# Gathers left out by pairs of slots, biases as three bf16 rows, and the first projection in pairs of tiles, in a graph network kernel

### What does this kernel compute?

```python
def _transformer_conv(h, src, dst, Wq, bq, Wk, bk, Wv, bv, Ws, bs, Wbeta):
    q = (h @ Wq.T + bq)[dst].reshape(-1, HEADS, D_HEAD)
    k = (h @ Wk.T + bk)[src].reshape(-1, HEADS, D_HEAD)
    v = (h @ Wv.T + bv)[src].reshape(-1, HEADS, D_HEAD)
    alpha = jnp.sum(q * k, axis=-1) / float(np.sqrt(D_HEAD))
    # softmax over the edges of each target node
    out = jax.ops.segment_sum((a[:, :, None] * v).reshape(-1, f), dst, num_segments=n)
    x_r = h @ Ws.T + bs
    beta = jax.nn.sigmoid(jnp.concatenate([out, x_r, out - x_r], axis=-1) @ Wbeta.T)
    return beta * x_r + (1.0 - beta) * out

h = jax.nn.gelu(x @ Wi.T + bi, approximate=False)          # 64 -> 128 features
for i in range(4):
    res = h
    h = _layer_norm(_transformer_conv(h, ...) + res, ln_g[i], ln_b[i])
    h = jax.nn.gelu(h @ W1[i].T + b1[i], approximate=False) @ W2[i].T + b2[i] + h
return h @ Wo.T + bo
```

### What was edited?

Three things. The slots of a chunk are gathered in pairs: slots 0 and 1 always, and each further pair only if its first id, of the tile's first node, is not the dummy (`has_pair`, in nested conditions on GpSimd and on SyncE, which counts what has to land). The fp32 biases are split once, on VectorE, into three bf16 values whose sum is the bias, held in three partitions; the bias matmul becomes one bf16 matmul with K=3. And the first projection (64 input features) turns two tiles in one transpose, five tiles in three, and multiplies each half with a copy of `wi` that lies in the same partitions.

```diff
-        def has_upper(eng, g, u, whole):
-            middle = eng.value_load(ids[0:1, u, CH // 2:CH // 2 + 1], min_val=0, max_val=DUMMY)
-            return (DUMMY - middle) * GMAX + whole > g
+        def has_pair(eng, g, u, s, whole):
+            first_id = eng.value_load(ids[0:1, u, s:s + 1], min_val=0, max_val=DUMMY)
+            return (DUMMY - first_id) * GMAX + whole > g
...
 # SyncE, pass_on
-                        sp.reg_add(landed[u], landed[u], 16 * (CH // 2))
-                        with sp.If(has_upper(sp, g, u, whole)):
-                            sp.reg_add(landed[u], landed[u], 16 * (CH // 2))
+                        sp.reg_add(landed[u], landed[u], 32)
+                        with sp.If(has_pair(sp, g, u, 2, whole)):
+                            sp.reg_add(landed[u], landed[u], 32)
+                            with sp.If(has_pair(sp, g, u, 4, whole)):
+                                sp.reg_add(landed[u], landed[u], 32)
+                                with sp.If(has_pair(sp, g, u, 6, whole)):
+                                    sp.reg_add(landed[u], landed[u], 32)
                         wait_count(sp, rows_ld[u], landed[u])
...
 # GpSimd
+            def gather_pair(u, first, rows_ld, table, rows):
+                for s in (first, first + 1):
+                    pool.indirect_dma_start(rows[:, u, s, :], None, table,
+                                            bass.IndirectOffsetOnAxis(ap=ids[:, u, s:s + 1], axis=0)).then_inc(rows_ld[u], 16)
+                pool.reg_add(landed[u], landed[u], 32)
...
-                        for s in range(CH // 2):
-                            pool.indirect_dma_start(...)
-                        pool.reg_add(landed[u], landed[u], 16 * (CH // 2))
-                        with pool.If(has_upper(pool, g + u, u, whole)):
-                            for s in range(CH // 2, CH):
-                                pool.indirect_dma_start(...)
-                            pool.reg_add(landed[u], landed[u], 16 * (CH - CH // 2))
+                        gather_pair(u, 0, rows_ld, table, rows)
+                        with pool.If(has_pair(pool, g + u, u, 2, whole)):
+                            gather_pair(u, 2, rows_ld, table, rows)
+                            with pool.If(has_pair(pool, g + u, u, 4, whole)):
+                                gather_pair(u, 4, rows_ld, table, rows)
+                                with pool.If(has_pair(pool, g + u, u, 6, whole)):
+                                    gather_pair(u, 6, rows_ld, table, rows)
...
 # VectorE, between the records' ranks and the load of posn
+            nc.vector.memset(ones_rows[:, :], 1.0)
+            nc.vector.memset(bias_rows[0:1, :], 0.0)
+            nc.vector.memset(bias_mid, 0.0)
+            nc.vector.memset(bias_low, 0.0)
+            dve.wait_ge(S["w_ld"], W_LOADS)
+            dve.drain()
+            for level, split in enumerate((bias_rows[0:1, :], bias_mid, bias_low)):
+                pieces = ((split[:, 0:LT * 4 * HID + D], bias_f), (split[:, b2_at:], b2_f))
+                for rounded, rest in pieces:
+                    nc.vector.tensor_copy(rounded, rest)
+                dve.drain()
+                if level < 2:
+                    for rounded, rest in pieces:
+                        nc.vector.tensor_tensor(rest, rest, rounded, ALU.subtract)
+                    dve.drain()
+            dve.drain().then_inc(S["bias_split"], 1)
...
 # SyncE, after the load of posn
+            sp.wait_ge(S["bias_split"], 1)
+            sp.dma_start(bias_rows[1:2, :], bias_mid).then_inc(S["bias_ld"], 16)
+            sp.dma_start(bias_rows[2:3, :], bias_low).then_inc(S["bias_ld"], 16)
...
 # TensorE, project and outer
-                nc.tensor.matmul(p_wide[bank][:, :], ones_row[:, :], bqkvs_row[:, bass.ds(layer, 1), :], start=True, stop=False)
+                nc.tensor.matmul(p_wide[bank][:, :], ones_rows[:, :], bqkvs_rows[:, bass.ds(layer, 1), :], start=True, stop=False)
...
-                nc.tensor.matmul(column(i), ones_row[:, :], b2_row[:, bass.ds(layer, 1), :], start=True, stop=False)
+                nc.tensor.matmul(column(i), ones_rows[:, :], b2_rows[:, bass.ds(layer, 1), :], start=True, stop=False)
...
 # TensorE, first_products; ScalarE copies each turned pair in one piece
-                for i in range(G):
-                    if i >= 2:
-                        wait_count(pe, S["xT_ready"], j * G + (i - 1))
-                    turn(i, y, i % 2, "x1_ready", j + 1, "x1_turned", rows=D)
-                for i in range(G):
-                    wait_count(pe, S["xT_ready"], j * G + (i + 1))
-                    nc.tensor.matmul(column(i), h1T[0:D, i * P:(i + 1) * P], wi[:, :], start=True, stop=True).then_inc(S["hi_done"], 1)
+                wait_count(pe, S["x1_ready"], j + 1)
+                for k in range(XP):
+                    rows = min(2, G - 2 * k) * D
+                    if k >= 2:
+                        wait_count(pe, S["xT_ready"], j * XP + (k - 1))
+                    nc.tensor.transpose(p_turn[k % 2][0:rows, 0:P], x_pairs[:, k * P:k * P + rows], ident[:, :]).then_inc(S["x1_turned"], 1)
+                for i in range(G):
+                    if i % 2 == 0:
+                        wait_count(pe, S["xT_ready"], j * XP + (i // 2 + 1))
+                    at = i % 2 * D
+                    nc.tensor.matmul(column(i), h1T[at:at + D, i // 2 * P:(i // 2 + 1) * P], wi[at:at + D, :], start=True, stop=True).then_inc(S["hi_done"], 1)
```

More of the change, by code:

```diff
@@ L58, in build @@
     LAG = G + 2
+    XP = -(-G // 2)
     RESULTS = ((0, T - G), (T - G, T))
@@ L66, in build @@
     DB = Q // 4
-    W_LOADS = 16 * (2 + LT + 2 + 1 + 6 + 2)
+    W_LOADS = 16 * (2 + LT + 2 + 1 + 6 + 3)
     ctx = ExitStack()
@@ L169, in build @@
         floors = sb("floors", [P, LS])
-        wi = sb("wi", [D, HID])
+        wi = sb("wi", [2 * D, HID])
         wqkvs = sb("wqkvs", [P, LT + 1, 4 * HID])
@@ L176, in build @@
         bi_bc = sb("bi_bc", [P, HID])
-        ones_row = sb("ones_row", [1, P])
-        bqkvs_row = sb("bqkvs_row", [1, LT + 1, 4 * HID])
-        b2_row = sb("b2_row", [1, LT, HID])
+        ones_rows = sb("ones_rows", [3, P], BF16)
+        bias_w = (LT + 1) * 4 * HID + LT * HID
+        b2_at = (LT + 1) * 4 * HID
+        bias_rows = sb("bias_rows", [3, bias_w], BF16)
+        bqkvs_rows = bias_rows[:, 0:b2_at].rearrange("a (l n) -> a l n", l=LT + 1)
+        b2_rows = bias_rows[:, b2_at:].rearrange("a (l n) -> a l n", l=LT)
         wbeta_bc = sb("wbeta_bc", [P, LT, 3 * HID])
@@ L204, in build @@
         rstd = sb("rstd", [P, T])
+        x_pairs = y[:, :, :].rearrange("p i f -> p (i f)")[:, 0:G * D]
         h1 = sb("h1", [P, G, HID])
@@ L211, in build @@
         triw = sb("triw", [P, G, 3 * HID])
+        bias_f = turned_work[0:1, 0:LT * 4 * HID + D]
+        b2_f = wv[0:1, :, :, :].rearrange("a v s w -> a (v s w)")[:, 0:LT * HID]
+        bias_mid = tri[0:1, :, :, :].rearrange("a i c f -> a (i c f)").bitcast(BF16)[:, 0:bias_w]
+        bias_low = triw[0:1, :, :].rearrange("a i f -> a (i f)").bitcast(BF16)[:, 0:bias_w]
         NC = G
@@ L265, in build @@
             lists_ready lists_st halves_ready halves_turned halvesT_ready hot2_ready hot2_used next_ld src_i_ld
-            disorder_ready s_hot s_turned s_copied s_product s_placed s_stored cq_ready xnat_ld x3_ready big_done""".split()
+            bias_split bias_ld disorder_ready s_hot s_turned s_copied s_product s_placed s_stored cq_ready xnat_ld x3_ready big_done""".split()
         S = {n: sem(n) for n in names}
@@ L336, in _ @@
                 sp.dma_start(w2[:, layer, :, :], t_in["w2t"][layer].rearrange("(c k) n -> k c n", k=P)).then_inc(S["w_ld"], 16)
-            sp.dma_start(wi[:, :], t_in["wi"]).then_inc(S["w_ld"], 16)
+            for at in (0, D):
+                sp.dma_start(wi[at:at + D, :], t_in["wi"]).then_inc(S["w_ld"], 16)
             sp.dma_start(b1_row[:, :], t_in["b1"].rearrange("l (c k) -> (l c) k", k=P)).then_inc(S["w_ld"], 16)
@@ L341, in _ @@
                 sp.dma_start(tile[:, :, :].rearrange("p l n -> p (l n)"), flat.partition_broadcast(P)).then_inc(S["w_ld"], 16)
-            for tile, name in ((bqkvs_row[:, 0:LT, :], "bqkvs"), (b2_row[:, :, :], "b2")):
-                sp.dma_start(tile, t_in[name].rearrange("(a l) n -> a l n", a=1)).then_inc(S["w_ld"], 16)
-            sp.dma_start(bqkvs_row[:, LT, 0:D], t_in["bo"]).then_inc(S["w_ld"], 16)
+            for tile, name in ((bias_f[:, 0:LT * 4 * HID], "bqkvs"), (b2_f, "b2")):
+                sp.dma_start(tile, t_in[name].rearrange("(a l) n -> a (l n)", a=1)).then_inc(S["w_ld"], 16)
+            sp.dma_start(bias_f[:, LT * 4 * HID:], t_in["bo"]).then_inc(S["w_ld"], 16)
             sp.dma_start(bi_bc[:, :], t_in["bi"].partition_broadcast(P)).then_inc(S["w_ld"], 16)
@@ L512, in gather @@
                         wait_count(pool, ids_ld[u], 16 * k + 16)
-                        for s in range(CH // 2):
```

(28 more changed lines are left out.)

### What did one profiled run look like?

How to read it: one execution, slowest core, us unless ns; L and a number is a source line. 1 busy time by engine, 2 the same in 40 slices (tenths; PEclk the granted TensorE clock), 3 DMA queues, 4 the chain that set the end, 5 groups by cost and what they waited for, 6 DMA issues and landing times.

```text
span 6206.0 us, 87889 instructions
## 1 busy us (share of the span) xinstructions
PE 3233.9 (52%) x16088; PEld 2755.2 (44%) x16089; DVE 3150.5 (51%) x5715; ACT 1212.5 (20%) x2564; POOL 3613.8 (58%) x3778
## 2 busy tenths in 40 slices
PE   5016967754455556443555573445555634455555
PEld 5016967424344444243444452344444434444443
DVE  4523533225566555355566643555566345665563
ACT  0002300111122222111222231112222211122222
POOL 0210011047777776577777756777777477777773
PEclk9999999656666666555766666666767655676666
DMA  1002255134444443444444424444444244444431
GB/s 54 6 8 56 75 186 201 55 71 109 107 109 106 107 108 85 82 108 107 109 107 107 107 73 95 108 107 108 107 107 107 65 103 108 107 107 107 107 104 27
DMA packets 290837, 592.20 MB, mean 95 GB/s; under 512 B 150027, under 2 KB 152489, under 8 KB 282710
## 3 DMA queue, kind: packets, MB, share of 16 engines
q0 software_dynamic: 178608, 493.68, 31.5%
q1 hardware_dynamic: 112062, 97.08, 5.3%
HBM read 552.21 MB, written 39.48 MB: 95 GB/s over the span
## 4 chain that ended last, share of the span: by engine, by line
POOL 37%; issue 26%; PE 14%; DMA 7%; DVE 6%; POOLq 4%; DVEq 3%; SPq 2%; ACT 1%; ACTq 0%
POOL pool_a L514 20%; POOL pool_a L519 16%; PE psum L1316 4%; DMA pool_a<-kvtab,ids 3%; POOLq L299 2%; DMA ids<-slot_ids 2%; PE psum L1386 2%; PE psum L1385 2%; PE psum L1336 2%; PE psum L1275 1%; DVE pool_a L639 1%; POOLq L517 1%; PE psum L1422 1%; SPq L418 1%; DVE score L899 1%
## 5 line engine op out<-in xcount | busy, mean ns | idle before, releaser
L1422 PE MATMUL psum<-wv,ident 128*128 x8352 | 1818.3, 403 | 2192.4 <-DVE wv L918 2175.4
L1422 PEld LDWEIGHTS psum<-wv,ident 128*128 128x128 f32 x8352 | 1708.9, 301 | 2348.5 <-issue 2348.5
L514 POOL DMA_INDIRECT pool_a<-kvtab,ids x1856 | 1786.1, 962 | 629.5 <-issue 596.6
L519 POOL DMA_INDIRECT pool_a<-kvtab,ids x1664 | 1579.9, 949 | 506.8 <-issue 496.8
L893 DVE TENSOR_TENSOR prod<-pool_a,psum 128x1024 f32<-128x1024 f32 x464 | 566.3, 1220 | 1337.4 <-SPq L379 1229.2
L1169 ACT ACT_TABLE_LOAD x384 | 492.7, 1283 | 1969.3 <-DVE delta L903 1877.3
L913 DVE TENSOR_TENSOR wv<-pool_a,psum 128x1088 f32 x464 | 597.4, 1288 | 170.1 <-issue 170.1
L899 DVE TENSOR_REDUCE score<-prod 128x1088 f32 x464 | 597.5, 1288 | 103.9 <-issue 103.9
L532 POOL DMA_INDIRECT xtab<-pool_b,posn x50 | 47.9, 959 | 625.3 <-DVEq L699 619.4
L532 POOL DMA_INDIRECT kvtab<-pool_b,posn x100 | 102.4, 1024 | 458.4 <-ACTq L1137 420.5
L1169 ACT ACTIVATE expo<-delta x464 | 121.9, 263 | 760.4 <-DVE delta L903 756.2
(11 more groups left out here) (206 smaller groups left out, 3276.7 us busy)
## 6 DMA issues: line engine op xcount, KB each, us to landing
pool_a<-kvtab,ids POOLq DMA_INDIRECT x3520
arena<-counts SPq DMA_DIRECT2D x60, 800.0 KB
counts<-pool_b SPq DMA_DIRECT2D x52, 400.0 KB
pool_a<-counts SPq DMA_DIRECT2D x15, 800.0 KB
ids<-slot_ids SPq DMA_DIRECT2D x464, 4.0 KB, 2.3
pool_a<-xtab SPq DMA_DIRECT2D x3, 800.0 KB
slot_ids<-pool_b SPq DMA_DIRECT2D x116, 4.0 KB, 1.4
pool_a<-natural SPq DMA_DIRECT2D x1, 1600.0 KB, 6.3
```

The lines of the kernel that those rows point to most:

```text
L514: pool.indirect_dma_start(rows[:, u, s, :], None, table, bass.IndirectOffsetOnAxis(ap=ids[:, u, s:s + 1], axis=0)).then_inc(rows_ld[u], 16)
L519: pool.indirect_dma_start(rows[:, u, s, :], None, table, bass.IndirectOffsetOnAxis(ap=ids[:, u, s:s + 1], axis=0)).then_inc(rows_ld[u], 16)
L1422: mm = nc.tensor.matmul(p_acc[:, 0:HEADS * VW], ident[:, :], wv[:, bass.ds(g % 2, 1), s, :], start=(s == 0), stop=(s == CH))
```

### How long did it take before?

| | before |
|---|---|
| median of 3 runs | 6221.97 us (6216.57 to 6232.68) |
| profiled execution, its own time | 6207.87 us |
| its span in the trace | 6206.0 us |
| granted TensorE clock, mean | 0.709 of full |
| GpSimd busy | 3613.8 us (58%), 3778 instructions |
| TensorE matmul busy | 3233.9 us (52%) |
| VectorE busy | 3150.5 us (51%) |
| ScalarE busy | 1212.5 us (20%) |
| chain that ended last | GpSimd 37%, issue 26%, TensorE 14%, DMA 7%, VectorE 6% |

### What did the forecast say?

GpSimd's gathers were taken to pace the gather stages, TensorE the first projections. Savings of 115 (gathers) + 38 (first projections' biases) + 4 (pairs of turns) + 52 (tails) = 209 us gave 6013 us, range 5960 to 6080.

### What happened to the run time?

The kernel now needs 3.3% less time.

| | before | after |
|---|---|---|
| median | 6223.68 us (6216.57 to 6232.68) | 6016.6 us (6015.61 to 6022.93) |
| ratio, 95% interval | | 0.9669 (0.9652 to 0.9685) |
| span of the profiled execution | 6206.0 us | 6014.5 us |
| gathers of key and value rows | 3520 | 3432 |
| granted TensorE clock, mean | 0.709 | 0.72 |

The four runs of before are those of the comparison. The medians lie 207 us apart, the two profiled executions 191.5 us: the profiled one of before was 16 us shorter than its median.

What follows compares the result with a forecast made beforehand.

Steps and rivals of the forecast that it cites:

- a condition hides behind a gather: Gather stages, GpSimd: a condition is worked out behind a running gather, the step keeping the same 1.25 us.
- shorter bias matmuls shorten the stretches that TensorE paces: First projections and tails: bias matmul from 2.00 us as fp32 to about 0.48 as bf16, 1.5 saved.
- what a gather left out gives back: Gather stages: 1.25 us for each gather left out, 135 us in all, 115 after waits for slot lists and landing rows.
- the first projection by pairs: First projections, TensorE: pairs of turns give 4 us.
- two more conditions per chunk at 0.5 us each: Rival, GpSimd: 928 further conditions don't hide behind gathers, 464 us, time about 6475 us; chance of slower 0.05.
- How many gathers go: Gather stages: about 27 of the gathers per layer left out, 108 in all, from last chunks and a padding chunk.
- The first projections: Before the gathers, TensorE sets the pace: 38 of the bias line's 50 us go, and pairs of turns give 4.
- The tails: Tail of each layer: 13 of the two bias lines' 17.5 us go, 52 us over four layers.
- The split of the biases: Preparation, VectorE: some 20 us of splitting lies where VectorE waits for the records and costs nothing.

### Why was the prediction right, and which of its terms were not?

The prediction was a sum of 209 us and a time of 6013 us; the measured medians are 6223.68 and 6016.6 us, ratio 0.9669 (0.9652 to 0.9685). Direction and total hold, and so do two parts of the mechanism: a condition hides behind a gather, and shorter bias matmuls shorten the stretches that TensorE paces. A third part failed, what a gather left out gives back, and the rise of the clock was left out. Three of the terms were off, and that they cancelled was luck.

**What made the kernel faster, by parts.** Each part alone: the pairs of slots took 6139.2 us, the bf16 biases 6106.94 us, the first projection by pairs 6194.25 us, against 6212.06 us in those comparisons. That is 73, 105 and 18 us. The biases are the largest part, and the main cause of the gain: a projection's bias matmul takes 0.37 to 0.60 us as bf16 with K=3 where it took 2.0 us as fp32 with K=1, all 125 of them 54.2 us in place of 199.8, and in the first projections and the tails TensorE sets the pace.

**A condition costs GpSimd nothing.** This was the step on which a slower kernel hung: two more conditions per chunk at 0.5 us each would have been 464 us. The 392 chunks that still have eight slots take 10.19 us after and 10.18 us before, with three conditions in place of one. Right.

**How many gathers go.** Forecast: about 27 a layer, from half of the 25 last chunks and a padding chunk. It was 22: five chunks from four to two slots and six from eight to six, and no padding chunk (the 116 chunks of a layer are all real). Too high by a fifth, about 25 us of the 135 us from which the forecast started.

**What a gather left out gives back.** Forecast: 115 us, nearly the full 1.25 us for each. Measured: 59.5 us for 88 gathers. This is the step that failed (each gather left out was to give back nearly its 1.25 us), and the failure has an exact place. The 24 chunks cut from eight to six slots went from 240.1 to 180.0 us, all of it. The 20 cut from four to two went from 117.4 to 113.9 us, 3.5 us for 40 gathers. Before GpSimd can gather a chunk, SyncE has to fetch the chunk's slot list (the ids of the rows), and SyncE waits for the rows of the chunk two back before it does. Where the rows came last, the list was issued 3.2 us after that chunk's last gather began, and GpSimd started 3.0 to 4.3 us later: a chunk in between, which starts 1.25 us after that gather, has to last 5.0 to 6.2 us to hide it. Four slots (5 us) nearly do, two (2.5 us) don't: at the first such chunk GpSimd stood idle for 4.02 us. With slots 2 and 3 gathered always, 40 gathers more, the kernel took 6006.59 us, no longer than after, and these chunks took 5.70 us. The wait for rows is not the only one: VectorE has to finish the chunk four back too, since the list goes into its buffer. In the kernel after, the rows came last at 13 of the 20 lists behind two-slot chunks and VectorE, 0.2 to 0.8 us behind them, at 7. Two things stay unshown: why VectorE is late at these chunks, and whether more buffers would help.

With the list fetched before the wait for the rows the kernel took 5972.49 us, 44 us less. By the profiles, only 20 us of that lay behind two-slot chunks, where 8 of the 20 waits vanished and the other 12 ended with VectorE; 35.6 us came from the wait for the ninth chunk's list in each layer, which the kernel before had as well and the forecast did not see. The rows for the short chunks had been there before: the chain named waits for slot lists with 2% of the span, and short chunks already took 5.05 to 5.87 us.

**The first projections.** Forecast: 42 us. The first gather came 54.5 us earlier, with 5 us lost on the way. The bias line's share of the chain fell from 50 to 11 us, 39 us where 38 were forecast; one bias matmul took 0.60 us at the lower clock where 0.48 had been estimated. What was left out is the clock: the weights' matmul, unchanged, fell from 50 to 39 us on the chain, as the granted clock rose from 0.50 (all of it at the lower of the two levels, 1.2 of 2.4 GHz) to 0.67. With the biases alone it rose to 0.63, with the first projection alone it stayed at 0.50. And the first projection by pairs, forecast at 4 us, brought the first gather 9.7 us forward by itself.

**The tails.** Forecast: 52 us. Measured: 77.4 us; with the biases alone 60.3 us and with the pairs of slots alone 7.6 us. Here too the clock rose, from 0.62 to 0.76 in the first tail and in the others from between 0.60 and 0.62 to between 0.68 and 0.72, which no term had. How much of the 25 us too few is the clock was not measured: with the biases alone the first tail had 0.66. (A tail from the last gather on was 95 to 97 us before, the last one 125; the forecast's 118 us began with some 22 us of gathers.)

**The split of the biases.** Forecast: hidden, at no cost. VectorE was indeed waiting then, but its copies and subtractions slowed five of GpSimd's stores from 0.96 to between 1.61 and 2.45 us, and these are on the path: 5 us. The Trainium skill ("SBUF — State Buffer", section "SBUF: two separate sides") says that GpSimd can't write the descriptors of its DMAs while VectorE runs an operation that holds the port pair the two share. The trace agrees: each of the five long stores overlaps one of VectorE's operations of 1.25 or 2.35 us and ends 0.82 to 0.84 us after it, as if it had waited for its end; three memsets of 1.34 us lengthened none.

So the forecast of 115 us for the pairs of slots was 55 us too high, and those of 42 and 52 us together 38 us too low, with the 5 us of the split inside the measured sum. 191.5 us between the two profiles came close to 209 because these errors have opposite signs; that the medians lie 207 us apart, closer still, is the 16 us by which the profiled run of before was short of its median.

### What carries over to other kernels?

When a loop skips work, its gain ends where another engine's chain through the loop is longer than what is left: sort the loop's passes by kind and compare their times, as here 10.01 to 7.50 us and 5.87 to 5.69 us, before pricing every skipped instruction alike. When a wait is removed by reordering an engine's work, look at what the new order makes the others wait for: fetching the list first with three conditions behind it cost 340 us, with the conditions ahead it gained 44 us. Where such a reordering gains, look where: 35.6 us of it here came from one wait a layer that the change had not made. And a stretch bound by TensorE at the low clock may give back more than the matmuls that are taken out: here 11 us on the chain of a matmul that was not touched.

### What did the runs show of the hardware?

The first projections had TensorE busy for 125.83 of 147 us, and the granted clock was 0.50, the lower of its levels (1.2 of 2.4 GHz), all the way; on the chain the K=1 fp32 bias matmuls (K is the number of rows that a matmul sums over) held as much time as the weights' matmuls, 50 us each. With these as K=3 bf16 matmuls TensorE was busy for 69.87 of 92 us and the mean clock was 0.67. The Trainium skill ("TensorE: Matmul & The Clock Gate", section "What's actually happening") puts the higher level with a busy array and the lower with an idle one. Here the stretch with the larger busy share had the lower clock, so the busy share alone does not tell the level. Which property of the bias matmuls (one row, fp32, their length) held the clock down was not tried.

GpSimd's stores by indirect DMA took up to 2.45 us in place of 0.96 beside VectorE operations on 2112 elements of a single partition: it does not take 128 partitions. In the four layers, where VectorE works on 128 partitions for more than half of the time, the gathers' mean was 956 ns, hardly over the 0.95 us of an undisturbed one.

The load of one slot list, 4 KB, is not of one length: in the kernel after GpSimd started 2.8 to 4.3 us after its issue behind the two-slot chunks, and 12.3 us after it at the ninth chunk of the first layer, where gathers kept the DMA engines busy for 84% of the time.
